# Two of each head's 32 adds moved from GpSimd to VectorE, read out of PSUM

### What does this kernel compute?

```python
sim = jnp.einsum('pbnhd,pkhd->pbnhk', q, pk_keys)
scores, idx = jax.lax.top_k(sim, PK_TOPK)
...
score = (scores[0][..., :, None] + scores[1][..., None, :]).reshape(b, n, HEADS, PK_TOPK * PK_TOPK)
final_scores, pk_idx = jax.lax.top_k(score, FINAL_TOPK)
...
final_scores = jax.nn.softmax(final_scores, axis=-1)
...
k = jnp.einsum('bnhk,bnhkd->bnhd', kv_scores, keys_table[ind])
v = jnp.einsum('bnhk,bnhkd->bnhd', kv_scores, values_table[ind])
```

### Which lines change?

VectorE makes chunks 0 and 19 of each head. It reads the first scores from PSUM banks 2 and 3 themselves, in two halves, two chunks ahead of the one it weighs; so chunk 0 is made while chunk 30 of the head ahead is weighed. GpSimd makes the other 30. A second semaphore, `dv_ready`, counts VectorE's adds, and the waits on a chunk look at the one that made it. TensorE waits for VectorE's adds of a head before it overwrites banks 2 and 3.

```diff
+ON_VECTOR = 0, 19
+VCH = len(ON_VECTOR)
+PCH = 2 * CH - VCH
...
+        def added(eng, h, c):
+
+            on_vector = len([x for x in ON_VECTOR if x <= c])
+            if c in ON_VECTOR:
+                eng.wait_ge(s.dv_ready, h * VCH + on_vector)
+            else:
+                eng.wait_ge(s.dp_ready, h * PCH + c + 1 - on_vector)
...
             def spread(h, c):
 
-                sp.wait_ge(s.dp_ready, nth(h, c))
+                if h or c >= NS:
+                    added(sp, *((h, c - NS) if c >= NS else (h - 1, c - NS + 2 * CH)))
...
-                if c == 0:
+                if c == 1:
                     pool.wait_ge(s.s0_out, 2 * h + 2)
                 tt(d_sb[:, c % ND], sp_sb[:, c % NS], s0r[:, h % 2], ALU.add).then_inc(s.dp_ready, 1)
 
             for h in range(H):
                 for c in range(2 * CH):
-                    add(h, c)
+                    if c not in ON_VECTOR:
+                        add(h, c)
...
             def exps(h, c):
-                act.wait_ge(s.dp_ready, NS + nth(h, c))
+                added(act, h, c)
...
+            def add(h, c):
+                g = h * 2 * CH + c
+                dve.wait_ge(s.w_ready, 2 * g + 2)
+                dve.wait_ge(sp_in[c % NS], 16 * (h * (2 * CH // NS) + c // NS + 1))
+                for a, (lo, hi) in enumerate(SPLIT):
+                    dve.wait_ge(s.s0_out, 2 * h + a + 1)
+                    last = nc.vector.tensor_tensor(d_sb[:, c % ND, lo:hi], sp_sb[:, c % NS, lo:hi], ps[:, 2 + a, 0:hi - lo], ALU.add)
+                last.then_inc(s.dv_ready, 1)
...
+            add(0, 0)
             for h in range(H):
                 for c in range(2 * CH):
+                    if c + 2 in ON_VECTOR:
+                        add(h, c + 2)
+                    if c + 2 - 2 * CH in ON_VECTOR and h < H - 1:
+                        add(h + 1, c + 2 - 2 * CH)
                     weigh(h, c)
...
                 if half == 0:
                     pe.wait_ge(s.next_done, NEXT_STEPS * h + 13)
+                    if h:
+                        pe.wait_ge(s.dv_ready, h * VCH)
```

More of the change, by code:

```diff
@@ L119 @@
 s1_stored settled even_ready
-sp0 sp1 sp2 sp3 sp4 sp5 sp6 sp7 dp_ready e_ready w_ready w_used acc0_done acc_read
+sp0 sp1 sp2 sp3 sp4 sp5 sp6 sp7 dp_ready dv_ready e_ready w_ready w_used acc0_done acc_read
 tab0 tab1 tab2 tab3 tab4 tab5 tab6 tab7
@@ L277, in settle @@
             eng.sem_inc(s.settled, 1)
-        def nth(h, c):
-            return h * 2 * CH + c + 1
+        def added(eng, h, c):
[4 more added lines that the diff above has]
+                eng.wait_ge(s.dp_ready, h * PCH + c + 1 - on_vector)
         firw = part(s0t[:], [128, NEARS, 2, D], stage=1)
@@ L485, in _ @@
             nc.gpsimd.memset(s1f[:, :, FLAT:WIDE], 0.0).then_inc(s.even_ready, 1)
-            pool.sem_inc(s.dp_ready, NS)
             nc.gpsimd.memset(rqa[:], 1.0)
@@ L619, in first_out @@
                 if half == 0 and h > 1:
-                    act.wait_ge(s.dp_ready, NS + (h - 1) * 2 * CH)
+                    act.wait_ge(s.dp_ready, (h - 1) * PCH)
                 lo, hi = SPLIT[half]
```

### Where does the old version spend its time?

How to read it: one execution, slowest core, us unless ns; L and a number is a source line. 1 busy time by engine, 2 the same in 40 slices (tenths; PEclk the granted TensorE clock), 3 DMA queues, 4 the chain that set the end, 5 groups by cost and what they waited for, 6 DMA issues and landing times.

```text
span 556.7 us, 8494 instructions
## 1 busy us (share of the span) xinstructions
PE 533.9 (96%) x2110; PEld 314.4 (56%) x2110; DVE 426.0 (77%) x1544; ACT 380.4 (68%) x879; POOL 446.2 (80%) x349
## 2 busy tenths in 40 slices
PE   4999799999999999999999999999999999969997
PEld 3557455555565556555655565565556555656552
DVE  3357788979988998999799989988987867653213
ACT  3325476877887869687877787787778686751261
POOL 5830698999999999999999999999999999700000
PEclk9975799999999999999999999999999999978998
DMA  7001987888889989998889899888988987000000
GB/s 242 1 2 57 328 266 283 287 307 307 267 284 282 310 278 305 301 343 308 274 279 308 283 296 286 302 282 278 291 301 277 283 275 246 4 1 1 0 1 14
DMA packets 50017, 125.79 MB, mean 226 GB/s; under 512 B 5760, under 2 KB 6480, under 8 KB 49968
## 3 DMA queue, kind: packets, MB, share of 16 engines
q1 hardware_dynamic: 49680, 124.96, 69.0%
q10 hardware_dynamic: 288, 0.30, 0.2%
HBM read 123.43 MB, written 1.80 MB: 225 GB/s over the span
## 4 chain that ended last, share of the span: by engine, by line
PE 76%; DVE 14%; ACT 5%; issue 3%; POOL 1%; DMA 1%; SPq 0%; DVEq 0%; ACTq 0%; POOLq 0%
PE ps L1423 51%; DVE rings L1047 6%; PE ps L1541 3%; PE ps L1334 2%; ACT ps L701 2%; PE ps L1460 1%; PE ps L1457 1%; PE ps L1490 1%; PE ps L1264 1%; PE ps L1469 1%; PE ps L1576 1%; PE ps L1568 1%; PE ps L1439 1%; PE ps L1607 1%; PE ps L1371 1%
## 5 line engine op out<-in xcount | busy, mean ns | idle before, releaser
L504 POOL TENSOR_TENSOR rings<-sp_sb,s0t 128x770 f32<-128x770 f32 x256 | 420.5, 1695 | 20.4 <-ACT s0t L622 17.7
L1423 PE MATMUL ps<-rings,tab_sb 128*128 128x384 f32 (+1 forms) x1024 | 361.6, 498 | 4.7 <-issue 3.1
L701 ACT ACTIVATE ps<-rings,eps_sb 128x384 f32<-128x384 f32 (+1 forms) x512 | 278.6, 576 | 85.1 <-DVE rings L1047 75.0
L1047 DVE SCALAR_TENSOR_TENSOR rings<-rings,ps 128x384 f32<-128x384 f32 (+1 forms) x512 | 260.3, 549 | 53.2 <-ACT ps L701 45.9
L1423 PEld LDWEIGHTS ps<-rings,tab_sb 128*128 128x128 f32 x1024 | 183.2, 190 | 140.3 <-DVE rings L1047 37.8
L939 DVE MATCH_REPLACE8 zbc<-zbc,kv 128x64 f32<-128x64 f32 x96 | 19.1, 207 | 0.0
L1334 PE MATMUL ps<-m_sb,x 64*128 64x256 f32 x48 | 18.1, 526 | 0.1
L935 DVE MAX8 zbc<-kv 128x8 f32<-128x64 f32 x96 | 15.8, 211 | 2.7 <-ACT kv L592 2.6
L768 ACT ACTIVATE sp_sb<-ps,bn 128x386 f32<-128x386 f32 x16 | 10.4, 669 | 8.9 <-PE ps L1568 4.9
L943 DVE MAX8 zbc<-zbc 128x8 f32<-128x64 f32 x98 | 16.1, 212 | 0.0
L1541 PE MATMUL ps<-s0t 128*128 128x386 f32 x44 | 16.1, 501 | 0.0
(11 more groups left out here) (298 smaller groups left out, 543.5 us busy)
## 6 DMA issues: line engine op xcount, KB each, us to landing
sp_sb<-s1d SPq DMA_DIRECT2D x256, 385.0 KB, 4.5
tab_sb<-in_table SPq DMA_DIRECT2D x64, 256.0 KB, 4.9
zbc<-zd SPq DMA_DIRECT2D x8, 384.5 KB, 5.8
s1d<-s0t SPq DMA_DIRECT2D x4, 385.0 KB, 5.0
s0t<-in_moe_w SPq DMA_DIRECT2D x5, 256.0 KB, 5.3
zbc<-in_pkw SPq DMA_DIRECT2D x1, 256.0 KB, 4.5
wqo_sb<-in_wqo SPq DMA_DIRECT2D x1, 256.0 KB, 4.7
const_sb<-in_const ACTq DMA_DIRECT2D x1, 224.5 KB, 3.7
```

Source lines behind the costliest of these rows:

```text
L504: tt(d_sb[:, c % ND], sp_sb[:, c % NS], s0r[:, h % 2], ALU.add).then_inc(s.dp_ready, 1)
L701: nc.scalar.activation(ps[:, a, 0:hi - lo], d_sb[:, c % ND, lo:hi], ACT.Exp, bias=eps_sb[:, 2:3]).then_inc(s.e_ready, 1)
L1047: nc.vector.scalar_tensor_tensor(w_sb[:, c % NW, lo:hi], d_sb[:, c % ND, lo:hi], 0.0, ps[:, a, 0:hi - lo], ALU.is_ge, ALU.mult).then_inc(s ...
L1423: last = mm(ps[:, 4 + a, 0:hi - lo], tab_sb[:, c // GRP, c % GRP], w_sb[:, c % NW, lo:hi], start=(c == 0), stop=(c == 2 * CH - 1))
```

### How long did it take before?

| what | value |
| --- | --- |
| time, median of 3 | 558.83 us (556.79 to 559.03) |
| the profiled execution | 558.46 us, its span 556.7 us |
| busy over the span | TensorE 533.9, GpSimd 446.2, VectorE 426.0, ScalarE 380.4 us |
| busy in the 55 us from 249 to 304 | TensorE 54.82, GpSimd 55.00, VectorE 50.57, ScalarE 43.17 us |
| GpSimd's 256 adds | from 60.2 to 481.5 us, 1534 to 1873 ns each |
| chain that ended last | TensorE 76%, VectorE 14%, ScalarE 5%, GpSimd 1% |
| TensorE's granted clock from 84 to 469 us | 1.00 |

### What was predicted before the run?

GpSimd was taken to bound the head loop in throughput, though hardly waited for; 9 to 11 us of VectorE's adds against 8 us saved gave plus 1 to 3 us, so 560 us, range 552 to 567.

### What happened to the run time?

Change in run time: +0.87%.

The changed kernel takes 562.96 us (median of 22 runs), the kernel before 557.38 us (median of 22): ratio 1.0087, 95% interval 1.0068 to 1.0106, about 5 us slower. The profiled execution of the changed kernel is the longest of its 22 (570.42 us, a span of 568.6 us); about half of its excess lies outside the heads, where TensorE's granted clock was lower (a mean of 0.84 from 494 to 568 us, against 0.89 from 488 to 557 us before), so the heads are compared here, where the clock was 1.00 in both.

What follows compares the result with a forecast made beforehand.

Steps and rivals of the forecast that it cites:

- GpSimd is always busy but hardly waited for, so its relief of 3.4 us a head is worth little.: Head loop: taking two adds a head from GpSimd frees 3.4 us, but only about 0.9 us a head is collectable.
- ScalarE waited 5.6 us in six heads for GpSimd, so some 8 us can be collected in all.: Exponentials' waits for GpSimd's adds: about 0.9 us a head, some 8 us in all, saved by the change.
- The two adds cost VectorE 2.2 us a head, about 0.3 us of each hidden, more for chunk 0, so 1.1 to 1.4 us a head.: VectorE's four half adds a head, partly hidden in idle time, lengthen the loop by 1.1 to 1.4 us a head.
- Net 1 to 3 us, 560 us.: Whole kernel: 9 to 11 us added against 8 us saved, so plus 1 to 3 us, 560 us.
- the gain: Head loop: waits for GpSimd's adds saved by its relief, some 8 us in all.
- the price: Head loop: time added by VectorE's two adds a head, 9 to 11 us in all.
- The other side, the two adds wholly inside VectorE's waits and the kernel at about 551 us: Adds fit VectorE's waits for ScalarE (5 us a head), relief collected in full; faster by over 0.5%: 0.30.

### Why was the prediction right on the whole, and where it was not?

The main cause of the loss is one of the two adds. VectorE's add of chunk 19 stands at chunk 17, right behind 1.3 us of search for the best 16, where TensorE's backlog of weighed chunks has run out and the chain runs through VectorE; there it lengthened the time from one weighing to the next from 2.22 to 3.14 us, and TensorE stood idle for 0.99 us. The step grew so in six heads, by 5.5 us in all, of the 5.6 us between the two medians (557.38 and 562.96 us). With that add alone moved, a head took 53.33 us instead of 52.46; with chunk 0 alone moved, 52.48; with both, 53.26.

*GpSimd is always busy but hardly waited for, so its relief of 3.4 us a head is worth little.* Right. GpSimd was busy for 55.00 of 55 us, yet with its two adds a head left out and VectorE's too, the time did not move (ratio 0.9996, 0.9962 to 1.0030). The chain of the kernel before could have told it: none of GpSimd's adds stands on it. The Trainium skill, page "Perfetto Trace Analysis", section "Identifying the Most-Contended Engine", says to optimise the engine with the highest occupancy first, and to judge TensorE's headroom by its rate of arithmetic and the share of its weight loads, not by the share of its matmuls. From 249 to 304 us that points at GpSimd (55.00 of 55 us) and away from TensorE, whose loads took 32.48 us, though its matmuls took 54.82. The measurements decide otherwise: GpSimd's relief bought nothing, and leaving out 8 of a head's 128 gather matmuls on TensorE on top of it did shorten the head.

*ScalarE waited 5.6 us in six heads for GpSimd, so some 8 us can be collected in all.* This step failed: nothing was collected (559.35 us with the relief alone, 558.6 us before). The prediction weighed only the loop of ScalarE and VectorE and left TensorE out. A wait that vanishes is a gain only if nothing else is due at the same time. In the kernel before, the chain went through TensorE for 76% of the span, for some 78 us of every two heads' 105; in that part ScalarE and VectorE running earlier can only lengthen TensorE's backlog. With 8 of a head's 128 gather matmuls left out on top of GpSimd's relief, a head fell from 52.50 to 51.98 us and TensorE's share of the chain from 77% to 42%. So TensorE was the limit that the relief met, and the loop of ScalarE and VectorE is the one after it, some 0.5 us a head away. What the same cut on TensorE gives without GpSimd's relief was not tried.

*The two adds cost VectorE 2.2 us a head, about 0.3 us of each hidden, more for chunk 0, so 1.1 to 1.4 us a head.* Right in kind, too high in sum: 0.80 us a head. A half add took 543 ns, and both halves in a row 1.00 us, since they overlap a little. The two places differ far more than was said. Chunk 0's add cost 0.02 us a head: VectorE had waited 0.63 us for ScalarE ahead of that weighing, where ScalarE is held up by its copies, and the chain there was TensorE's. The row of before:

```profile
221.23 1.02 DVE L1047 SCALAR_TENSOR_TENSOR rings<-rings,ps 128x384 f32<-128x384 f32 x2 [0.63 <-ACT ps L701]
```

Chunk 19's cost 0.87 us, next to nothing of it hidden. Taking much the same hidden time at both places is the error here.

*Net 1 to 3 us, 560 us.* Measured were about 5 us, 562.96 us. Both terms were too large, the gain by 8 us (it is 0) and the price by 3 to 5 us (about 6 us over all heads, not 9 to 11), and they made up for each other in part. That the time forecast came as near as 3 us is luck to that extent. *The other side, the two adds wholly inside VectorE's waits and the kernel at about 551 us*, did not come about with chunk 19, but nearly so with chunk 11, ahead of whose place VectorE had waited 0.61 us for ScalarE: with chunks 0 and 11 on VectorE a head took 52.64 us and the kernel 557.46 us against 558.58. Even so there was no gain to 551 us, as there was nothing to collect from GpSimd.

That GpSimd itself was neither slowed nor sped up by the add beside it is shown by its own adds: a mean of 1695 ns before and 1686 ns after, and in the changed kernel 1685 ns for the 16 that ran beside an add of VectorE. The Trainium skill, page "SBUF — State Buffer", section "SBUF: two separate sides", says that VectorE and GpSimd share a pair of ports which one instruction holds alone while it runs, on VectorE's side among others an operation with two inputs in SBUF, against an instruction of GpSimd that reads SBUF. VectorE's add had one of its two inputs in PSUM, and the trace shows no such hold; how it would have gone with both in SBUF no run here shows.

What stays open: why ScalarE still waited 3.8 us in six heads for GpSimd after it had two adds a head fewer. GpSimd then waited 15.4 us for VectorE's buffers in the same stretch, so it may have started late and arrived late, but this was not tried. Since none of its adds was on the chain before, this does not touch the result.

### What carries over to other kernels?

Before taking work off an engine that is always busy, look whether its instructions stand on the chain that ended last, and leave the work out and time it: here that would have shown at once that there was nothing to gain. Before putting work on an engine with idle time, look for the places where it holds the chain and has no wait to fill: the same 1 us add cost 0.02 us at one chunk and 0.87 us at another, and about 0.2 us at a third, where VectorE held the chain but had been waiting 0.61 us for ScalarE. In a pipeline where several engines are almost full, a wait in the table is no promise of a gain, as the next engine takes it over.

### What did the runs show of the hardware that was not expected?

The last stretch behind the heads, some 281 matmuls in every kernel, took 68 us at a mean granted clock of 0.90 and 75 us at 0.82, the two being means over time at the level of 2.4 GHz and time at 1.2 GHz. That is as large as the effect under study, and it does not follow the heads: with chunk 0 alone on VectorE the heads took 52.48 us, as before, and yet the last 75 us had a clock of 0.82. The row of that run, from 482 to 557 us: us, busy times of TensorE, its loads, VectorE, ScalarE and GpSimd, granted clock, DMA.

```profile
482.00:557.00 75.00, 67.54 (x281) 38.83 (x280) 22.50 (x76) 24.71 (x64) 0.00 (x0) 0.82 0.01 3
```

The stretch ahead of the first of the seven heads varied as well: it ended at 120.31 us before and at 114.14 us with chunk 0 alone on VectorE, with a mean granted clock of 0.86 and of 1.00 from 60 to 84 us. Whether this is chance of the single execution or goes with the kernel is open: with chunk 19 alone on VectorE all six executions took 568.79 us or more, though a head was only 0.07 us longer than in the changed kernel, whose median is 562.96 us.

This is why the profiled spans of two kernels can differ by more than their heads, and why the lengths of a head, at a granted clock of 1.00 throughout, were the better measure here: they agreed to 0.01 us between the changed kernel and the one with the two adds made twice, whose total times were 562.96 and 568.35 us.
